# Down projection on split operands, and shared buffers for the global steps

**Profiler page.** The page is one execution under the profiler, slowest core; times in us unless marked ns, Lnnn a source line. Parts: engine busy times, 40 slices in busy tenths (PEclk is TensorE's granted clock), DMA queues, the critical chain, the costliest instruction groups (busy, mean ns, idle before and its releaser), DMA issues.

```text
span 3419.3 us, 84646 instructions
## 1 busy us (share of the span) xinstructions
PE 3247.9 (95%) x27712; PEld 2769.8 (81%) x27712; DVE 2693.8 (79%) x8031; ACT 2179.4 (64%) x6535; POOL 1778.0 (52%) x1088
## 2 busy tenths in 40 slices
PE   3999998899999999999999999999999999999997
PEld 2777777788888888888888888888888888888886
DVE  6786878878787878788787778787887878787874
ACT  2565656767676767666666766676676757676763
POOL 5221124655566555656555665546565556655550
PEclk9999999999999999999999999999999999999998
DMA  4000011000011000100000100001000001100001
GB/s 114 4 5 6 3 35 47 1 1 0 7 36 39 2 0 0 43 14 27 1 0 11 33 31 10 1 0 42 15 27 1 0 6 36 39 2 0 0 0 50
DMA packets 45094, 58.72 MB, mean 17 GB/s; under 512 B 15632, under 2 KB 32012, under 8 KB 44696
## 3 DMA queue, kind: packets, MB, share of 16 engines
q1 hardware_dynamic: 43288, 51.11, 4.7%
q0 software_dynamic: 1536, 4.20, 0.4%
HBM read 51.10 MB, written 4.19 MB: 16 GB/s over the span
## 4 chain that ended last, share of the span: by engine, by line
PE 72%; DVE 12%; issue 8%; ACT 6%; DMA 0%; DVEq 0%; POOL 0%; ACTq 0%; POOLq 0%; SPq 0%
PE S L584 10%; PE A L470 8%; PE A L472 7%; PE A L471 7%; PE A L645 6%; PE T L490 4%; PE S L517 4%; PE T L542 4%; PE O L562 4%; PE S L633 2%; PE O L567 2%; PE S L635 2%; PE S L634 2%; DVE t L1247 2%; ACT Pr L915 2%
## 5 line engine op out<-in xcount | busy, mean ns | idle before, releaser
L1553 POOL TENSOR_TENSOR qr<-qr,t 128x512 f32<-128x512 f32 x448 | 599.7, 1339 | 950.9 <-DVE t L1247 950.9
L915 ACT ACTIVATE Pr<-Pr,nm 128x128 f32<-128x128 f32 x1536 | 594.6, 389 | 269.3 <-DVE nm L1186 269.3
L470 PE MATMUL A<-Wh,xsh 128*128 128x512 f32 x1344 | 580.3, 432 | 6.0 <-DVE xT L1347 6.0
L471 PE MATMUL A<-Wl,xsh 128*128 128x512 f32 x1344 | 533.0, 397 | 0.0
L472 PE MATMUL A<-Wh,xsl 128*128 128x512 f32 x1344 | 532.6, 396 | 0.0
L1562 POOL TENSOR_TENSOR rn<-ssq,minus_half 128x32 f32<-128x32 f32 x96 | 520.7, 5424 | 0.0
L1574 POOL TENSOR_TENSOR qr<-qr,rn 128x512 f32<-128x512 f32 x384 | 447.5, 1195 | 7.5
L1186 DVE CUSTOM_DVE_ANT_0 Pr<-S,mk 128x128 f32<-128x128 f32 x1920 | 424.9, 285 | 24.1 <-issue 23.7
L584 PE MATMUL S<-OT,Wo 128*128 128x256 f32 x1792 | 416.1, 380 | 7.8 <-DVE G L1308 7.0
L925 ACT ACTIVATE PT<-T 128x512 f32<-128x512 f32 x480 | 263.8, 598 | 219.1 <-PE T L542 217.7
L1247 DVE TENSOR_TENSOR t<-raw,tab 128x512 f32<-128x512 f32 x448 | 399.6, 892 | 0.0
(11 more groups left out here) (149 smaller groups left out, 7790.0 us busy)
## 6 DMA issues: line engine op xcount, KB each, us to landing
Wraw<-in_l_wqkv SPq DMA_DIRECT2D x72, 256.0 KB, 2.9
W1raw<-in_l_w SPq DMA_DIRECT2D x6, 1408.0 KB, 5.8
Wo<-in_l_wo SPq DMA_DIRECT2D x6, 1024.0 KB, 5.4
W<-in_l_w SPq DMA_DIRECT2D x6, 640.0 KB
kept<-hT SPq DMA_DIRECT2D x8, 256.0 KB, 2.5
qr<-kept SPq DMA_DIRECT2D x1, 2048.0 KB, 8.6
tab<-in_tab_l SPq DMA_DIRECT2D x6, 256.0 KB, 3.4
Wraw<-in_wq SPq DMA_DIRECT2D x4, 256.0 KB, 5.7
```

The costliest lines, as they stand in the source:

```text
L470: mm(ps[:, :], xsh[:, k, toks], Wh[:, k, kind, cols], start=(k == 0 and b.q.kind == "L"), stop=False)
L471: mm(ps[:, :], xsh[:, k, toks], Wl[:, k, kind, cols], start=False, stop=False)
L915: last = f(x, x, ACT.Exp, bias=nm[:, u % 2, i:i + 1], scale=-1.0, accum_out=rs[:, u % 2, i:i + 1])
L1553: p.tensor_tensor(chunk(slot), chunk(slot), t2[:, slot % 2, :], ALU.add).then_inc(g_add, 1)
```

**Starting point.**

| what | value |
| --- | --- |
| time, median of 3 runs (lowest to highest) | 3420.56 us (3419.97 to 3421.07) |
| the profiled execution's own time, its span | 3421.15 us, 3419.3 us |
| mean granted TensorE clock | 0.993 |
| busy over the span: PE, DVE, ACT, POOL | 95%, 79%, 64%, 52% |
| busy in the local step from 2094.0 to 2145.5 us (51.5 us): PE, DVE, ACT, POOL | 51.22, 40.19, 35.19, 29.26 us |
| down projection (L645): records of PE | 1152, 381 ns mean |
| ACT copy of 128x512 (L925) | 598 ns mean |
| GpSimd subtraction for the weight split, 128x1024 (L1582) | 2499 ns mean |
| PE's longest waits for one place inside the steps: the variance (L1270), the transposed probabilities (L925), the scaled probabilities (L1225) | 15.0, 13.6, 13.1 us in all |

**Reference program.**

```python
DIM, DEPTH, HEADS, DIM_HEAD, WINDOW = 256, 6, 16, 64, 64
DIM_INNER = int(DIM * 4 * 2 / 3)          # 682

def ffn_layer(x, g, bln, W1, b1, W2, b2):
    mu = x.mean(-1, keepdims=True)
    var = ((x - mu) ** 2).mean(-1, keepdims=True)
    xn = (x - mu) / jnp.sqrt(var + 1e-05) * g + bln
    hg = xn @ W1 + b1
    a, gate = jnp.split(hg, 2, -1)
    return a * jax.nn.gelu(gate, approximate=False) @ W2 + b2

for i in range(DEPTH):
    x = attn_layer(shift_tokens(x), Wqkv[i], q_scale[i], k_scale[i], Wo[i]) + x
    x = ffn_layer(shift_tokens(x), ln_g[i], ln_b[i], W1[i], b1[i], W2[i], b2[i]) + x
return x
h = h + _L0_attn_ref(_layernorm(h, axis=-1), ...)     # global, causal
h = h + _L0_ffn_ref(_layernorm(h, axis=-1), ...)      # the six layers
```

**Change tried.** The down projection's two operands are kept as high and low parts, and each product is three float32r passes. ACT makes the high part of the hidden values (`cut_hidden`), DVE the low part (`hidden_low`), in three parts per step. Once per layer, in the middle of its third step, ACT and GpSimd split the weight W2 (`cut_w2`). To hold the new tiles, the third part of the probabilities and of their transposes (needed in global steps only), `qz` and `bias` get tensors of their own that share places with others; `nt` is dropped, `qz` is zeroed later and by DVE.

```diff
+        with ExitStack() as global_only:
+            PrX = ... [P, 2, 2, 2, P] ; PTX = ... [P, 2, 2, P] ; qz = ... [P, 2, 2, P]
         W1h = sb("W1h", [P, KD, W1N], f32r)
-        W2 = sb("W2", [P, MT, DIM])
+        with ExitStack() as raw_weights:
+            W2 = raw_weights.enter_context(nc.sbuf_tensor("W2", [P, MT, DIM], f32))
+        W2l = sb("W2l", [P, MT, DIM], f32r)
+        W2h = sb("W2h", [P, MT, DIM], f32r)
...
-        G = sb("G", [P, MT, SEQ])
+        with ExitStack() as raw_hidden:
+            G = raw_hidden.enter_context(nc.sbuf_tensor("G", [P, MT, SEQ], f32))
+        Gl = sb("Gl", [P, MT, SEQ], f32r)
+        Gh = sb("Gh", [P, MT, SEQ], f32r)
...
-        Pr = sb("Pr", [P, 2, 2, 2, 3, P])
+        Pr = sb("Pr", [P, 2, 2, 2, TT, P])
-        PT = sb("PT", [P, 2, 2, 3, P])
+        PT = sb("PT", [P, 2, 2, TT, P])
...
+        def parts(slot):
+            m = 2 * (slot - 3)
+            if m + 1 < MT - 1:
+                return [(slice(0, P), slice(m, m + 2))]
+            return [(slice(0, P), slice(m, m + 1)), (slice(0, MLAST), slice(m + 1, m + 2))]
...
...
 # TensorE, down(b, o)
-                    pe.wait_ge(w_2, 32 * (b.d.layer + 1))
-                    pe.wait_ge(v_hid, 4 * (b.n_d + 1))
+                    pe.wait_ge(g_w2l, b.d.layer + 1)
+                    pe.wait_ge(v_gl, 3 * (b.n_d + 1))
                 for m in range(MT):
-                    last = mm(A[1][:, o * SEQ:(o + 1) * SEQ], W2[:, m, o * P:(o + 1) * P], G[:, m, :],
-                              start=(m == 0), stop=(m == MT - 1))
+                    mm(to, W2h[:, m, cols], Gh[:, m, :], start=(m == 0), stop=False)
+                    mm(to, W2h[:, m, cols], Gl[:, m, :], start=False, stop=False)
+                    last = mm(to, W2l[:, m, cols], Gh[:, m, :], start=False, stop=(m == MT - 1))
...
...
 # ScalarE
+            def cut_w2(b):
+                act.wait_ge(w_2, 32 * (b.q.layer + 1))
+                f(W2h[:, 0:MT - 1, :], W2[:, 0:MT - 1, :], ACT.Copy)
+                f(W2h[0:MLAST, MT - 1, :], W2[0:MLAST, MT - 1, :], ACT.Copy).then_inc(a_w2h, 1)
+            def cut_hidden(b, slot):
+                act.wait_ge(v_hid, 4 * b.n_f + slot - 1)
+                for rows, tiles in parts(slot):
+                    last = f(Gh[rows, tiles, :], G[rows, tiles, :], ACT.Copy)
+                last.then_inc(a_gh, 1)
...
                     evac_q(b, 3)
+                if third:
+                    cut_w2(b)
                 if b.q:
                     evac_chunk(b, 6)
+                if ffn:
+                    cut_hidden(b, 3)
+                if b.q:
                     evac_chunk(b, 7)
                 if b.a:
                     evac_p(b, 2)
+                if ffn:
+                    cut_hidden(b, 4)
...
                     evac_chunk(b, 9)
+                if ffn:
+                    cut_hidden(b, 5)
                 if b.a:
                     evac_p(b, 3)
...
...
 # VectorE
+            def hidden_low(b, slot):
+                dve.wait_ge(a_gh, 3 * b.n_f + slot - 2)
+                for rows, tiles in parts(slot):
+                    last = v.tensor_tensor(Gl[rows, tiles, :], G[rows, tiles, :], Gh[rows, tiles, :].bitcast(f32),
+                                           ALU.subtract)
+                last.then_inc(v_gl, 1)
...
                     maxima(b, 3)
+                if ffn:
+                    hidden_low(b, 3)
                 if b.q:
                     rotate(b, 5)
...
                     scale_p(b, 3)
+                if ffn:
+                    hidden_low(b, 4)
                 if b.q:
                     rotate(b, 6)
                     rotate(b, 7)
                     norms(b, 1)
+                if ffn:
+                    hidden_low(b, 5)
                 if b.a:
                     evac_o(b, 3)
...
...
 # GpSimd
+            def cut_w2(b):
+                pool.wait_ge(a_w2h, b.q.layer + 1)
+                x, y = slice(0, MT - 1), slice(0, MLAST)
+                p.tensor_tensor(W2l[:, x, :], W2[:, x, :], W2h[:, x, :].bitcast(f32), ALU.subtract)
+                p.tensor_tensor(W2l[y, MT - 1, :], W2[y, MT - 1, :], W2h[y, MT - 1, :].bitcast(f32),
+                                ALU.subtract).then_inc(g_w2l, 1)
...
+                if b.q is not None and b.q.kind == "L" and isinstance(b.q.seq, int) and b.q.seq == 2:
+                    cut_w2(b)
                 if b.q:
                     add_turned(b, 5)
```

More of the change, by code:

```diff
@@ L133, in tower_kernel @@
             gu = before_stack.enter_context(nc.sbuf_tensor("gu", [P, SEQS * TT, DIM], f32))
+        with ExitStack() as global_only:
+            PrX = global_only.enter_context(nc.sbuf_tensor("PrX", [P, 2, 2, 2, P], f32))
+            PTX = global_only.enter_context(nc.sbuf_tensor("PTX", [P, 2, 2, P], f32))
+            qz = global_only.enter_context(nc.sbuf_tensor("qz", [P, 2, 2, P], f32))
         W1h = sb("W1h", [P, KD, W1N], f32r)
-        W2 = sb("W2", [P, MT, DIM])
+        with ExitStack() as raw_weights:
+            W2 = raw_weights.enter_context(nc.sbuf_tensor("W2", [P, MT, DIM], f32))
+        W2l = sb("W2l", [P, MT, DIM], f32r)
+        W2h = sb("W2h", [P, MT, DIM], f32r)
         with ExitStack() as before_stack:
@@ L146, in tower_kernel @@
         bO = sb("bO", [P, KD])
-        bias = sb("bias", [P, HALF], f32r)
         pick = sb("pick", [P, 6], f32r)
@@ L164, in tower_kernel @@
         rn = sb("rn", [P, 2, 4 * 8])
-        nt = sb("nt", [P, 4 * 8])
         minus_half = sb("minus_half", [P, 1])
@@ L170, in tower_kernel @@
         kT = sb("kT", [P, 2, 2, SEQ])
-        qz = sb("qz", [P, 2, 2, P])
-        Pr = sb("Pr", [P, 2, 2, 2, 3, P])
+        Pr = sb("Pr", [P, 2, 2, 2, TT, P])
         nm = sb("nm", [P, 2, 8])
@@ L188, in tower_kernel @@
         bG = sb("bG", [P, MT])
+        with ExitStack() as global_only:
+            bias = global_only.enter_context(nc.sbuf_tensor("bias", [P, HALF], f32r))
         xnh = sb("xnh", [P, KD, SEQ], f32r)
@@ L226, in tower_kernel @@
         w_o, w_1, w_2, w_tab = sem("w_o"), sem("w_1"), sem("w_2"), sem("w_tab")
-        zeroed, tail_zeroed = sem("zeroed"), sem("tail_zeroed")
+        zeroed, tail_zeroed, qz_zeroed = sem("zeroed"), sem("tail_zeroed"), sem("qz_zeroed")
         pe_e, pe_n, pe_y = sem("pe_e"), sem("pe_n"), sem("pe_y")
@@ L236, in tower_kernel @@
         a_xs, a_warm = sem("a_xs"), sem("a_warm")
-        a_wh, a_w1h = sem("a_wh"), sem("a_w1h")
+        a_wh, a_w1h, a_w2h, a_gh = sem("a_wh"), sem("a_w1h"), sem("a_w2h"), sem("a_gh")
         v_bias = sem("v_bias")
@@ L247, in tower_kernel @@
         v_aff = sem("v_aff")
-        g_wl, g_w1l = sem("g_wl"), sem("g_w1l")
+        g_wl, g_w1l, g_w2l = sem("g_wl"), sem("g_w1l"), sem("g_w2l")
+        v_gl = sem("v_gl")
         g_root, g_rn = sem("g_root"), sem("g_rn")
@@ L540, in turn_p @@
                         at = (2 * e + x) * P
-                        of = Pr[:, u % 2, e, i, x, :] if i < 2 else Pr[:, u % 2, e, x, 2, :]
+                        of = Pr[:, u % 2, e, i, x, :] if i < 2 else PrX[:, u % 2, e, x, :]
                         last = nc.tensor.transpose(ps[:, at:at + P], of, idf[:, :])
@@ L563, in values @@
                         if b.a.kind == "G":
-                            mm(to[:, P:SEQ], V[:, 0, cols], p[:, 2, :], start=True, stop=False)
+                            mm(to[:, P:SEQ], V[:, 0, cols], PTX[:, a, e, :], start=True, stop=False)
                             last = mm(to[:, P:SEQ], V[:, 1, cols], p[:, 1, :], start=False, stop=True)
@@ L641, in down @@
                     take("A1", v_out, b.n_d + 1)
-                    pe.wait_ge(w_2, 32 * (b.d.layer + 1))
-                    pe.wait_ge(v_hid, 4 * (b.n_d + 1))
+                    pe.wait_ge(g_w2l, b.d.layer + 1)
+                    pe.wait_ge(v_gl, 3 * (b.n_d + 1))
+                to, cols = A[1][:, o * SEQ:(o + 1) * SEQ], slice(o * P, (o + 1) * P)
                 for m in range(MT):
-                    last = mm(A[1][:, o * SEQ:(o + 1) * SEQ], W2[:, m, o * P:(o + 1) * P], G[:, m, :],
-                              start=(m == 0), stop=(m == MT - 1))
+                    mm(to, W2h[:, m, cols], Gh[:, m, :], start=(m == 0), stop=False)
+                    mm(to, W2h[:, m, cols], Gl[:, m, :], start=False, stop=False)
+                    last = mm(to, W2l[:, m, cols], Gh[:, m, :], start=False, stop=(m == MT - 1))
                 if o == KD - 1:
@@ L783, in _ @@
             pe.wait_ge(s_const, N_CONST)
-            pe.wait_ge(zeroed, 6)
+            pe.wait_ge(zeroed, 5)
             def turn_norm(s, e):
@@ L900, in exps @@
                             i, j = 4 * e + 2 * a + 1, 8 + 2 * e + a
-                            x, y = Pr[:, u % 2, e, a, 1, :], Pr[:, u % 2, e, a, 2, :]
+                            x, y = Pr[:, u % 2, e, a, 1, :], PrX[:, u % 2, e, a, :]
                             f(x, x, ACT.Exp, bias=nm[:, u % 2, i:i + 1], scale=-1.0, accum_out=rs[:, u % 2, i:i + 1])
@@ L923, in evac_p @@
```

(24 more changed lines are left out.)

**Forecast.** The prediction took TensorE to bound the local steps. From 3420.6 us it took 41 for TensorE's saving, added 7 for late results and 6 for splitting W2: 3392 us, range 3376 to 3414.

**After the run.** Run time went up by 0.88%.

The changed kernel takes 3451.97 us (median of 4 runs, 3448.29 to 3452.79) against 3420.82 us before (4 runs, 3419.97 to 3422.84): ratio 1.0088, 95% interval 1.0071 to 1.0106. It is slower by 31 us. The profiled execution took 3448.29 us, its span is 3446.5 us (3419.3 before), and its mean granted clock 0.987 (0.993 before). It was the fastest of the four, so the traces show 27 us of the 31. In the experiments further down one run of the kernel before (6435.8 us), one with the first subtraction moved (3956.5) and one with the split moved (11550.8) were far longer than the others, and the ratios leave them out.

The account below looks back on a forecast made before the run.

Parts of the forecast that it names:

- The saving on TensorE: Down projection, local steps: float32r passes cut each half from 2.59 to 2.11 us; 41 us less over 48 steps.
- The price of the switch: First pass after float32 work on TensorE: about 0.10 us more, one additional switch per step, at the first half.
- the one that let the added DVE work hide: DVE idles 4 us a step before the last sum, so most added work hides; charged 0.15 us a step, 7 us.
- The size of the DVE work: Three subtractions on DVE per step, sized from a split subtraction of 693 ns: about 2 us a step.
- The split of W2: Splitting W2 costs 1 us in each of six layers, as GpSimd does about 4 us amid the rotations.
- The way named as strongest to a slower kernel: DVE work beside GpSimd delays probabilities and evacuations, 1.3 us a step beyond TensorE's saving: about 3440 us; slower 0.10.

**Why the prediction was wrong.**

The forecast was 3392 us (3376 to 3414); the kernel took 3452, 31 us slower than before instead of 29 faster. The main cause is the place of one new DVE subtraction in the middle of the step: it delays the multiply that sets a PSUM bank free, and TensorE waits for that bank. With this subtraction moved behind the multiply, and nothing else changed, the kernel took 3418.5 us, 33 less.

- **The saving on TensorE was right.** Forecast: each half of the down projection falls from 2.59 to 2.11 us, less one switch of 0.10, in all 0.86 us a step and 41 us over 48 steps. Measured in an ordinary step: TensorE reaches the output projection 0.88 us earlier than before; with the one subtraction moved, ordinary steps are 0.85 us shorter. The price of the switch was read at a pass whose neighbour ahead is itself a float32r pass. A pass behind float32 transposes shows nearly the same, though (start to start 0.21 us in the kernel before, 0.20 in the changed one, where 0.12 is usual), so the term stands.
- **The step that failed is the one that let the added DVE work hide.** The forecast reasoned that DVE idles 4 us a step just ahead of the step's last sum, that all three subtractions stand ahead of that place, and that most of their 2 us therefore hides; it charged 7 us in all. That idle time was still there after (170.1 us of 191.5), but an in-order engine's room at the end of a step says nothing of a result that is due in its middle. The first subtraction stands ahead of the FFN's last gated multiply, whose bank the output projection needs. In an ordinary step before, that multiply ended 0.40 us ahead of the projection's start. With the change TensorE comes there 0.88 us earlier, but the multiply, with 0.6 us of new work ahead of it, only 0.29 us (44.38 us behind the step's start in place of 44.67), and the margin is gone; with the subtraction moved it comes 0.88 us earlier too (43.79), and the margin is back at 0.40. At layer changes and in third steps TensorE already waited for the multiply before, 7.0 us in 15 cases, and it waited 38.8 us in 21 cases after. Moving the one subtraction cut this to 17.5 us; in the traces it brought 12.5 us in the 31 ordinary steps, 11.6 at the layer changes and 6.0 in the third steps. With it the kernel took 3418.5 us, a ratio of 0.9985 to before.
- **The size of the DVE work was too low as well.** Forecast 2 us a step, measured 3.6: the last of the three subtractions is two instructions and runs beside GpSimd, 1.88 us together. How much of the loss this size makes was not isolated; with all three subtractions moved to the end of the step the kernel took 3419.0 us, the same as with the first alone moved.
- **The split of W2 was sized at 1 us a layer; it was more.** The sum had counted GpSimd's own 4 us and not what they do to a DVE instruction next to it: a subtraction of 0.69 us took 2.41 beside the split, TensorE waited 2.56 us in place of 0.17, and then ran at 1.2 GHz (granted clock 0.50) for most of the 16 records behind, which took 5.41 us in place of 3.72. With GpSimd's part of the split moved alone, the kernel took 3435.9 us, 16 less than the changed one; in the traces 11 us of that lie in the six third steps, which had become 31 us longer in all. With both moves it took 3413.6.
- **The clock was left out.** The mean granted clock of 0.993 before did not mean the upper level throughout: as the lower level is 0.50, it comes to about 2 x 0.007 x 3419.3 = 48 us at 1.2 GHz, part of it in the last 47 us of the program, where the granted clock was 0.80. After the change 0.987 comes to about 2 x 0.013 x 3446.5 = 90 us. In the third step some 3.4 us at the lower level cost 1.69 us. At that rate the 42 us more cost about 20 us, an estimate: so much of the loss may be waits paid again.
- **The way named as strongest to a slower kernel was DVE work with GpSimd beside it that delays probabilities and evacuations by 1.3 us more a step than TensorE saves, to about 3440 us.** It named the right engines and not the place: the result that came late was the multiply that frees a bank. Nor was it even: ordinary steps gave back only 0.4 us, while the six third steps became 31 us longer and the ten steps at layer changes 10.
- **What remains open.** With both moves the kernel is still 22 us above the forecast. In its trace the third steps are 18 us longer than before and the steps at layer changes 4 us. At the start of a third step DVE's scaling of probabilities runs longer beside GpSimd's split of W1 (3.79 us against 2.28 in the changed kernel), TensorE waits for the sum behind it (2.72 us against 1.20), and the granted clock behind that wait was 0.50 where it had been 1.00. This was read from the timelines and not tested by itself; with all three subtractions late the split of W1 began earlier, and the start did not get better. At the end of a third step the last subtractions run beside the split of W2 (4.59 us for two), with both moves made.

On the contention: the Trainium skill, "SBUF — State Buffer", section "Who interferes with whom", says that a DVE instruction with two inputs in SBUF contends with a GpSimd instruction that reads SBUF, calls the shared port pair an exclusive lock for which the order of issue decides who blocks, and says that `tensor_reduce` on DVE never contends. The traces agree: the subtraction that came second ended 0.55 us behind GpSimd's long one, two rotations in the kernel with that subtraction moved ended 0.54 and 0.55 us behind theirs, and a reduction beside GpSimd kept its 0.67 us.

**What to carry to other kernels.**

Before placing new work on an in-order engine, look up who waits for each later result of that engine within the step, bank releases too, and how large the margin is: here it was 0.40 us in an ordinary step, and at some steps there was a wait already, which means no margin at all, whatever idle time the engine has at the end. Price a two-input DVE instruction by what GpSimd does in that stretch, not by its mean in the profile. A stall of TensorE can cost more than its own length, since the clock may fall behind it.

**What the runs showed of the hardware that was not expected.**

- TensorE's granted clock fell to 0.50 behind waits of 2.72 and 2.56 us and behind one of 1.90 us (in the kernel with the first subtraction moved), and stayed at 1.00 behind waits of 0.82, 1.20 and 1.61 us. The 16 records behind the wait of 2.56 us took 5.41 us in place of 3.72.
- A DVE subtraction of 128x512 took 0.69 us in an ordinary step and 2.41 us beside a GpSimd subtraction of 128x1280, which itself took 2.95 us.
- 18 float32r passes and the switch to them took 2.24 us where 12 records for 6 float32 products took 2.59: three passes are cheaper than one float32 product by 0.06 us at 128x256, the switch included.
